# Gathers in groups of eight instead of four between waits, in the first half of a recommendation kernel

**Trace summary.** The page is one execution under the profiler, slowest core; times in us unless marked ns, Lnnn a source line. Parts: engine busy times, 40 slices in busy tenths (PEclk is TensorE's granted clock), DMA queues, the critical chain, the costliest instruction groups (busy, mean ns, idle before and its releaser), DMA issues.

```text
span 967.8 us, 16556 instructions
## 1 busy us (share of the span) xinstructions
PE 778.1 (80%) x4672; PEld 316.0 (33%) x4672; DVE 653.9 (68%) x601; ACT 645.1 (67%) x5196; POOL 483.7 (50%) x518
## 2 busy tenths in 40 slices
PE   0478947679397679899954658789969999999999
PEld 0234524345243222333321212233323333333333
DVE  0376946668366566698953639568858799988970
ACT  0286956847436661689955329669939789999961
POOL 6555555555555555555555555555555555530000
PEclk9998977789788799899987879899979999999999
DMA  9411111111121111111121112111112111100000
GB/s 340 129 31 30 33 30 22 30 31 32 22 42 22 41 20 42 20 32 31 21 43 20 40 20 43 20 22 19 43 19 42 22 42 22 42 17 0 23 1 1
DMA packets 34645, 36.41 MB, mean 38 GB/s; under 512 B 18676, under 2 KB 20980, under 8 KB 34424
## 3 DMA queue, kind: packets, MB, share of 16 engines
q0 software_dynamic: 16384, 16.81, 9.5%
q1 hardware_dynamic: 18168, 18.53, 6.6%
HBM read 26.91 MB, written 0.01 MB: 28 GB/s over the span
## 4 chain that ended last, share of the span: by engine, by line
PE 46%; POOL 22%; DMA 18%; issue 11%; DVE 1%; DVEq 0%; ACT 0%; POOLq 0%
POOL rows L386 14%; PE y_ps L508 12%; DMA rows<-tbl_dram,idx 12%; PE y_ps L486 12%; PE sum_ps L522 9%; POOL kept_rows L386 8%; DMA kept_rows<-tbl_dram,idx 6%; PE layer_ps L538 2%; PE layer_ps L541 2%; PE y_ps L501 2%; PE y_ps L444 2%; PE y_ps L555 1%; PE y_ps L489 1%; DVE products L731 1%; PE y_ps L564 1%
## 5 line engine op out<-in xcount | busy, mean ns | idle before, releaser
L648 ACT ACTIVATE batch_products<-batch_products 128x64 f32<-128x64 f32 x2576 | 615.5, 243 | 199.1 <-DVE batch_products L742 199.0
L386 POOL DMA_INDIRECT rows<-tbl_dram,idx x384 | 362.1, 943 | 287.3 <-DMA rows<-tbl_dram,idx 102.7
L648 ACT ACTIVATION_READ_ACCUMULATOR batch_products<-batch_products 128x1 f32 x2576 | 487.4, 189 | 0.0
L731 DVE TENSOR_TENSOR products<-y_ps,xt 128x1024 f32<-128x1024 f32 (+1 forms) x224 | 255.7, 1198 | 58.8 <-PE y_ps L487 49.4
L742 DVE TENSOR_TENSOR batch_products<-y_ps,kept_rows 128x1024 f32<-128x1024 f32 x192 | 225.7, 1219 | 33.2 <-PE y_ps L510 27.0
L508 PE MATMUL y_ps<-kernel_sb,xt 64*128 64x512 f32 x384 | 209.1, 678 | 3.4 <-DVE xt L754 1.5
L510 PE MATMUL y_ps<-kernel_sb,xt 64*128 64x512 f32 x384 | 209.2, 678 | 0.0
L486 PE MATMUL y_ps<-xt,kernel_sb 64*128 64x512 f32 (+1 forms) x448 | 208.2, 600 | 0.3 <-DVE products L731 0.3
L487 PE MATMUL y_ps<-xt,kernel_sb 64*128 64x512 f32 (+1 forms) x448 | 208.2, 600 | 0.0
L386 POOL DMA_INDIRECT kept_rows<-tbl_dram,idx x128 | 120.9, 944 | 91.0 <-DMA kept_rows<-tbl_dram,idx 41.0
L522 PE MATMUL sum_ps<-products,selector 128*32 128x512 f32 (+1 forms) x1520 | 162.8, 543 | 4.2 <-ACT z_sb L618 1.7
(11 more groups left out here) (54 smaller groups left out, 440.7 us busy)
## 6 DMA issues: line engine op xcount, KB each, us to landing
kernel_sb<-pair_kernel_dram SPq DMA_DIRECT2D x15, 512.0 KB, 10.9
rows<-tbl_dram,idx POOLq DMA_INDIRECT x384, 2.4
special<-xt SPq DMA_DIRECT2D x48, 128.0 KB
kept_rows<-tbl_dram,idx POOLq DMA_INDIRECT x128, 2.5
special<-xt SPq DMA_DIRECT2D x32, 64.0 KB
w_sb<-w_dram SPq DMA_DIRECT2D x1, 1024.0 KB, 18.0
w_sb<-w_dram SPq DMA_DIRECT2D x1, 512.0 KB, 17.7
kernel_sb<-pair_kernel_dram SPq DMA_DIRECT2D x1, 256.0 KB, 3.1
```

The costliest lines, as they stand in the source:

```text
L386: pool.indirect_dma_start(rows_of(g, q, t)[:, h, :], None, tables[j], bass.IndirectOffsetOnAxis(ap=idx[:, n, j:j + 1], axis=0)).then_inc(l ...
L648: last = nc.scalar.activation(product, product, ACT.Copy, accum_out=batch_sums(unit)[:, column:column + 1])
L731: nc.vector.tensor_tensor(into[:, :, 0:size], y[:, :, 0:size], by, ALU.mult).then_inc(unit_done, 1)
```

**Starting point.**

| | before |
|---|---|
| time, median of 3 | 968.94 us (968.18 to 969.54) |
| the profiled execution's own time | 969.64 us |
| its span in the profile | 967.8 us |
| TensorE busy (matmul) | 778.1 us, 80% |
| VectorE busy | 653.9 us, 68% |
| ScalarE busy | 645.1 us, 67% |
| GpSimd busy | 483.7 us, 50% |
| gathers into `rows`, 384 of them | 943 ns each |
| gathers into `kept_rows`, 128 of them | 944 ns each |
| chain that ended last: TensorE, GpSimd, DMA | 46%, 22%, 18% |

**Computes.**

```python
e = jnp.stack([tbl_0[ids[:, 0]], ..., tbl_31[ids[:, 31]]], axis=1)   # (2048, 32, 64)
row_idx, col_idx = np.triu_indices(32, k=1)                          # 496 pairs
p = e[:, row_idx, :]
q = e[:, col_idx, :]
z = jnp.einsum('bpe,fpe,bpf->bp', p, kernel, q)                      # kernel (64, 496, 64)
h = jnp.concatenate([z, dense_ctx], axis=1)                          # (2048, 512)
h = jnp.maximum(h @ W_top1 + b_top1, 0.0)                            # 512 x 512
h = jnp.maximum(h @ W_top2 + b_top2, 0.0)                            # 512 x 256
y = h @ W_top3
```

**Change tried.** A flight is a run of gathers with no wait for a landing between them. Before, a flight was one pair of a two-tile segment (two tables, two tiles: four gathers) or one table of a four-tile segment (four gathers). After, it is two pairs in a two-tile segment (eight gathers) and one pair in the second chunk (eight gathers); in the third and fourth chunks it stays at four. The first gather of a flight waits until the field just before it has landed. In both kernels the first six pairs of the first segment, 24 gathers, wait for no landing. Rings and the order of the steps are as they were.

```diff
-FLIGHT = [field for field in FIELDS if not half(field[0]) or field[2] == 0]
-LANDED_FIRST = {field: (before[0], before[1], 1 if half(before[0]) else before[2])
-                for before, field in zip(FLIGHT, FLIGHT[1:]) if field[0] or field[1] > KEPT + 1}
+def opens_flight(field):
+    g, q, h = field
+    if half(g):
+        return h == 0 and q % 2 == 0
+    return h == 0 or chunk(g) > 1
+
+
+FLIGHT = [n for n, field in enumerate(FIELDS) if opens_flight(field)]
+LANDED_FIRST = {FIELDS[n]: FIELDS[n - 1] for n in FLIGHT if FIELDS[n] > (0, KEPT + 1, 1)}
```

**Predicted.** The prediction took GpSimd's gathers to pace the kernel up to about 430 us. Removing 29 waits at 1.47 us gives 43 us, of which 39 us were taken after small losses: 930 us, range 921 to 945 us.

**Effect.** New time over old: 0.9495, so faster.

The changed kernel took 921.09 us (median of 8, 919.32 to 924.02); the kernel before took 969.38 us in the same comparison (median of 8). The ratio of the comparison is 0.9495, 95% interval 0.9476 to 0.9514; the two medians by themselves give 0.9502, a saving of 48.3 us. On the 968.94 us of the first table the ratio gives 920.0 us, a saving of 48.9 us against the 39 us predicted, just under the low end of the range of 921 to 945 us.

A forecast was written before the change was run, and what follows sets the result against it.

The forecast's parts named there:

- That the chain turns on landings in the first two chunks: Up to about 430 us: gathers pace the kernel, TensorE waits for their landings, and the chain of waits alternates between both.
- That eight in flight don't slow the gathers: GpSimd's gathers: the first 24 run without waits at the same spacing, so eight in flight should not slow them.
- 29 waits at 1.47 us each, 43 us: GpSimd's first two chunks: each removed wait costs 1.77 us against a 0.30 us gap, giving back 43 us in all.
- a typical 2.25 us as landing plus ring check: GpSimd's longer waits: one of 2.25 us also holds a check of the ring, which stays as a cost.
- A typical value: GpSimd's removed waits: each taken to cost 1.77 us in place of the 0.30 us between free gathers.
- A few microseconds lost to full stretches, 39 of 43: Engines behind the gathers: few microseconds are lost to rings and full stretches, so 39 of the 43 us are saved.
- slack in TensorE's idle time only, 84 us: TensorE, seven slices from 50 to 400 us: 84 us idle, twice what has to go, so it can mostly follow.
- Longer landings and longer blocks at a lower clock, the way to a slower kernel: TensorE with eight in flight: longer landings, longer waits, lower clock eat the 43 us; chance of slower 0.03.
- The 972 us: Whole kernel: about the time left if longer landings and TensorE's longer waits at a lower clock eat the 43 us.
- That from the fourth chunk's first rows the chain is TensorE's own: From 713 us on: the chain is TensorE's own and simply starts earlier.

**Why the prediction was right in kind and too small in size.**

**What caused the measured gain.** GpSimd's stream of gathers, one indirect DMA after the other, paced the kernel through the first two chunks. 29 waits for a landing were taken out of it, and its third chunk began 50.05 us earlier (380.07 in place of 430.12 us). The span shrank by 50.2 us. With four memsets put on GpSimd at the 29 places, and still eight gathers between waits, the stream lost 26.2 us of its lead and the kernel took 946.05 in place of 921.09 us: it is the time on the stream that counts, not the number in flight.

**What the forecast had wrong.** It was 930 us, 39 us less than before, with a range of 921 to 945 us; the ratio gives 920.0 us. Two terms of its sum failed. The 43 us for the 29 waits were too small: they gave back 48.4 us, and the stream gained 50.05 us. And the 4 us taken off for rings and full stretches were not lost: in the profiled pair the span shrank by all that the stream gained. With 5.7 us from the removed waits, 1.7 us from the rest of the stream and about 4 us not lost, the 39 us become the 50.2 us of the profiled pair.

**That the chain turns on landings in the first two chunks: right.** All of the gain fell there. The rest of the kernel kept its length within 1 us.

**That eight in flight don't slow the gathers: right.** A gather took 943 ns with either number, the gap inside a flight stayed at 0.30 us, and the median landing in `rows` stayed 2.4 us after the issue of the gather. The prediction had argued it from the 24 gathers at the kernel's start that wait for nothing, and that held.

**29 waits at 1.47 us each, 43 us: the mechanism right, the size too low.** In the trace before, the 29 waits last 57.1 us together, and in the trace after GpSimd stands at the same places for 8.7 us, the gap that every gather has. They gave back 48.4 us, 1.67 us each. Three things were missed, two in the waits and one beside them:

- Some gathers also check that a place in `rows`, a ring of four pairs, is free again. The prediction read a typical 2.25 us as landing plus ring check and kept the check's share as a cost that stays. It doesn't stay. Eight of the removed waits, on the odd pairs from 9 to 15 in the two segments of the first chunk, also checked the ring; they had stood for 2.11 to 2.78 us and after the change stand for 0.30 or 0.31 us, with the check still in place. They gave back 2.0 us each, 4 us more than forecast in total.
- A typical value was taken for the mean. Of the other 21 waits three lasted longer than 1.77 us by more than a tenth: 2.29, 2.45 and 2.08 us. They are the other 1.5 us.
- The stream gained 1.7 us more than the removed waits gave back (50.05 - 48.35). The 29 waits that stay up to the third chunk account for it: 63.8 us in place of 65.9 us in sum, some longer (2.78 in place of 2.23 us) and some shorter (2.25 in place of 3.48 us).

**A few microseconds lost to full stretches, 39 of 43: wrong.** Nothing was lost at the full change: 50.05 us on the stream, 50.2 us of span in the profiled pair. By the timed runs, with 48.3 to 48.9 us saved, it was 1 or 2 us. The prediction had counted the slack in TensorE's idle time only, 84 us, and that was enough. The clock gave some more: of the 50 us up to the third chunk, 36.7 us came out of TensorE's idle time and 13.4 us out of its busy time. About 4 us of these 13.4 are work that now lies behind the start of the third chunk, an estimate from the 16 matmuls fewer; the rest goes with a granted clock of 0.93 in place of 0.87.

The Trainium skill, in "TensorE: Matmul & The Clock Gate", section "Why this matters for your kernels", warns that idle gaps between matmul bursts bring TensorE back to its slower clock. The trace agrees in direction: before, TensorE was busy for 27.7 of 50 us from 250 to 300 us, at a mean clock of 0.76; after, no slice of 50 us from 50 to 350 us had it busy for less than 38.6 us or at a mean clock below 0.86.

With only the first chunk changed the kernel took 947.27 us, with only the second 944.45 us, beside 967.73 us before. The timed savings, 20.5 and 23.3 us, are 4.5 us short of the 48.3 us of both by the medians, and 7 us short by the ratios, clear of their intervals. The profiled executions (23.4 and 26.5 us of span, each the fastest of four) and the streams (24.0 and 25.8 us) add up. Why the timed ends fall short when one part is done alone is left open.

**Longer landings and longer blocks at a lower clock, the way to a slower kernel: it didn't happen.** TensorE's waits for landings up to the third chunk fell from 86.1 to 47.6 us and the longest from 12.3 to 8.1 us; the clock rose. The 972 us that the prediction gave for this way have no working: with all of the 43 us gone it is 969 us.

**That from the fourth chunk's first rows the chain is TensorE's own: right.** With groups of eight in all chunks the kernel took 885.68 us, less than with the change by 33 us going by the ratios and 35 us by the medians. The third chunk and the start of the fourth gave it; the last stretch, 98% full with TensorE's work, changed by 3 us although 11 waits fewer lay in it.

A gather's 0.94 us on GpSimd is not the movement of its rows. The Trainium skill, "Perfetto Trace Analysis", section "DMA Instruction — SWDGE (GPSIMD)", says that the instruction's end in a profile is the end of descriptor generation. That fits this trace: the instruction ends after 0.94 us, the landing comes 2.4 us after its start, and the difference, 1.5 us, is just what a wait for the landing typically adds to the stream (1.77 less 0.30 us).

**What to carry to other kernels.**

When one engine issues a stream of transfers and every flight ends with a wait for its landing, the price of a wait is its idle time less the normal gap, and a longer flight saves it once for every wait removed; add up each removed wait in the trace instead of taking a typical one. Whether the saving reaches the end is read from the engine behind: its idle time in the same stretch, plus what its clock gives back when that idle time closes. A fall of its busy time between two cuts is the clock's only as far as the same work lies between them: count the matmuls. A wait that shares its place with another check can give back all of its time, so don't book the check's share as staying until a row shows it alone.

**What the runs showed of the hardware.**

In the trace before, the 60 gathers that checked for a free buffer and for a landing stood for 2.25 us in the median, and the 62 that waited for a landing without it for 1.76 us. In the trace after, the eight that checked the ring alone, already free, stood for 0.30 to 0.31 us. The 0.5 us appear only when both are checked at one gather; why was not tried.

Four dependent memsets of 128 x 128 floats on GpSimd took 1.01 us together: 0.205 us each and some 0.06 us between them, although one at the start of the kernel was followed by a 0.24 us gap ahead of the instruction that waited for it. An estimate made from that gap, 1.8 us for the four, was twice the 0.87 us that they cost.
